# Layer norms on another engine, a later step for the first expert's tokens, and value rows in sets of 32 partitions

**Trace summary.** One profiled execution on the slowest core, in us unless ns is written; L12 is line 12 of the kernel. 1 busy time (PEld: TensorE's weight loads), 2 busy tenths in 40 slices (PEclk: granted clock), 3 DMA queues, 4 the chain that ended last, 5 costly groups with the idle time before them and its releaser, 6 DMA issues.

```text
span 1744.1 us, 46463 instructions
## 1 busy us (share of the span) xinstructions
PE 1569.0 (90%) x17414; PEld 1253.7 (72%) x17414; DVE 983.6 (56%) x1929; ACT 989.4 (57%) x1700; POOL 1107.8 (64%) x876
## 2 busy tenths in 40 slices
PE   3479999999999999999999999999999999999997
PEld 3357777777777777777777777877777777777776
DVE  3344565746547564565656556565555746556553
ACT  2244756656565655656656565665556656565654
POOL 4456666767667575666766666575656756666665
PEclk8579999999999999999999999999999999999999
DMA  3310010100101010010101001010010101001000
GB/s 92 104 31 12 3 41 1 41 2 22 21 1 41 1 32 11 8 35 1 41 2 25 18 1 42 1 35 9 9 34 1 41 2 26 17 2 32 1 7 7
DMA packets 124317, 37.11 MB, mean 21 GB/s; under 512 B 84210, under 2 KB 122100, under 8 KB 124148
## 3 DMA queue, kind: packets, MB, share of 16 engines
q1 hardware_dynamic: 122912, 34.01, 8.5%
q10 hardware_dynamic: 1236, 0.44, 0.1%
HBM read 21.80 MB, written 12.62 MB: 20 GB/s over the span
## 4 chain that ended last, share of the span: by engine, by line
PE 49%; issue 15%; SPq 13%; POOL 9%; DMA 8%; ACT 4%; DVE 1%; ACTq 1%; POOLq 0%; DVEq 0%
PE ring L572 8%; PE ring L574 7%; PE ring L573 7%; DMA v_atr<-vS 6%; PE pair L499 6%; POOL hL L1107 5%; PE y_ps L572 4%; PE y_ps L573 3%; PE y_ps L574 3%; SPq L358 3%; SPq L354 3%; SPq L342 3%; PE ring L567 2%; SPq L362 2%; DMA Vst<-v_atr 1%
## 5 line engine op out<-in xcount | busy, mean ns | idle before, releaser
L1107 POOL TENSOR_TENSOR hL<-sh,hH 128x512 fp32r<-128x512 f32 x512 | 660.2, 1295 | 438.7 <-ACT hH L753 434.1
L1011 DVE TENSOR_TENSOR sh<-sh,ring 128x512 f32<-128x512 f32 x512 | 347.0, 680 | 353.4 <-PE ring L574 280.6
L788 ACT ACTIVATE sh<-ring 128x512 f32<-128x512 f32 x512 | 307.7, 601 | 404.0 <-PE ring L574 348.0
L753 ACT CAST hH<-sh 128x512 fp32r<-128x512 f32 x512 | 315.8, 617 | 20.5 <-DVE sh L1011 20.5
L572 PE MATMUL ring<-xsH,wH 128*128 128x512 f32 x512 | 221.5, 433 | 34.2 <-issue 20.2
L572 PE MATMUL y_ps<-hH,wH 128*128 128x512 f32 x512 | 216.0, 422 | 22.2 <-issue 11.9
L572 PE MATMUL ring<-x2H,wH 128*128 128x512 f32 x512 | 216.8, 424 | 0.0
L573 PE MATMUL y_ps<-hL,wH 128*128 128x512 f32 x512 | 202.7, 396 | 0.0
L574 PE MATMUL ring<-xsH,wL 128*128 128x512 f32 x512 | 201.4, 393 | 1.3 <-issue 1.3
L573 PE MATMUL ring<-x2L,wH 128*128 128x512 f32 x512 | 202.4, 395 | 0.0
L574 PE MATMUL y_ps<-hH,wL 128*128 128x512 f32 x512 | 201.9, 394 | 0.0
(11 more groups left out here) (132 smaller groups left out, 2486.2 us busy)
## 6 DMA issues: line engine op xcount, KB each, us to landing
x_in<-in_x SPq DMA_DIRECT2D x16, 256.0 KB, 3.7
v_loc<-vS SPq DMA_DIRECT2D x64, 64.0 KB
Vst<-v_loc SPq DMA_DIRECT2D x128, 32.0 KB, 2.1
out<-yo SPq DMA_DIRECT2D x16, 256.0 KB, 2.3
Vst<-v_atr SPq DMA_DIRECT2D x128, 24.0 KB, 1.9
v_atr<-vS SPq DMA_DIRECT2D x32, 86.0 KB
sh<-in_w_gate SPq DMA_DIRECT2D x8, 256.0 KB, 4.4
sh<-in_w_up SPq DMA_DIRECT2D x8, 256.0 KB, 3.1
```

Of the source, the lines that this page charges most:

```text
L753: sc.copy(hH[:, n % 4, :], sh[:, n % 4, :]).then_inc(hH_ready, 1)
L788: sc.activation(sh[:, n % 4, :], ring[GATE_BANK[n % FC]][:, :], ACT.Silu).then_inc(silu_ready, 1)
L1011: ve.tensor_tensor(sh[:, n % 4, :], sh[:, n % 4, :], ring[UP_BANK[n % FC]][:, :], ALU.mult)\
L1107: po.tensor_tensor(hL[:, n % 4, :], sh[:, n % 4, :], hH[:, n % 4, :].bitcast(F32), ALU.subtract)\
```

**Starting point.**

| | before |
| --- | --- |
| time, median of 3 runs | 1742.58 us (1741.39 to 1742.66) |
| the profiled execution's own time / its span | 1745.95 us / 1744.1 us |
| TensorE matmuls busy | 1569.0 us, 90% |
| VectorE busy | 983.6 us, 56% |
| ScalarE busy | 989.4 us, 57% |
| GpSimd busy | 1107.8 us, 64% |
| granted TensorE clock, mean | 0.971 of full speed |
| DMA | 37.11 MB, 21 GB/s on average |

**Reference program.**

```
att   = (softmax attention in chunks of 16 neighbouring tokens
         + the same in chunks of 16 tokens taken at stride 3) @ Wo.T + bo   # 16 heads of 8
x     = layernorm(x + att)
x     = layernorm(x + softmax((x Wxq + bxq)(ctx Wxk + bxk)^T / sqrt(128)) (ctx Wxv + bxv))
p     = softmax(x w_router);  q = softmax(x w_gating / 0.1);  cw = p q / (sum(p q) + 1e-9)
ffn   = sum over 8 experts of cw_e * ((silu(x Wgate_e) * (x Wup_e)) Wdown_e)  # 128 -> 512 -> 128
out   = layernorm(x + ffn)
layernorm(x) = (x - mean) / sqrt(var + 1e-5)
```

**Modification.** The three layer norms' last step, (x - mean) * rstd, moves from VectorE to ScalarE as an activation with a scale and a bias per row; GpSimd makes the bias, -mean * rstd, with two more small operations per norm. The first expert's scaled tokens of the next group leave the chunk loop: they become steps (xs0, xs1) of the table, and their transposes go to the second bank of the router's pair of banks instead of a bank of the ring. The value rows are stored in sets of 32 partitions each: the four local sets, and three strided ones without their tails, with the rest of the strided blocks read from the last local set, whose rows are padded. Local and strided loads wait for separate semaphores and are split in two halves each. The table AT has other chunks and places for many steps.

```diff
-LOC_DMAS = WIN * QUAD
-ATR_DMAS = 2 * WIN * QUAD
-ROW_DMAS = NLOC + DIL
+PARTS = ((NLOC + DIL, 0, 0), (NLOC + DIL, 1, 1), (NBLK - 1, 2, 1))
+LOC_DMAS = (WIN + len(PARTS)) * QUAD
+ATR_DMAS = WIN * QUAD
...
 AT = {
-    "PE": {("xt",): (0, 0), ("qk",): (1, 0), ("vn",): (2, 0), ("sc_last",): (2, 1), ("sc", 0): (2, 1),
-        ("sc", 1): (3, 0), ("sc", 2): (4, 1), ("sc", 3): (5, 1), ("av", 0, 0): (10, 2), ("av", 0, 1): (12, 1),
-        ("av", 1, 0): (13, 0), ("av", 1, 1): (13, 2), ("kv",): (14, 1), ("wo",): (14, 1), ("x1t",): (18, 0),
-        ("qx",): (19, 1), ("sx",): (20, 0), ("pt",): (21, 0), ("ax",): (22, 1), ("x2t",): (26, 0), ("rt",): (27, 0)},
-    "ACT": {("xt",): (0, 0), ("kp",): (0, 0), ("qk",): (1, 2), ("vn",): (2, 1), ("exps", 0): (4, 0),
-        ("exps", 1): (9, 2), ("oc",): (13, 0), ("kv",): (14, 0), ("x1t",): (18, 1), ("qx",): (18, 2),
-        ("ex",): (20, 2), ("pt",): (21, 2), ("x2t",): (26, 0), ("cw",): (27, 0)},
-    "DVE": {("qk",): (0, 1), ("k2",): (1, 2), ("sc_last",): (2, 1), ("sm", 0): (3, 0), ("rs", 0): (4, 1),
-        ("sm", 1): (6, 2), ("tr", 0): (9, 1), ("rs", 1): (10, 0), ("tr", 1): (11, 0), ("ot",): (13, 2),
-        ("wo",): (15, 0), ("ln1",): (16, 1), ("sx",): (19, 2), ("pt",): (20, 1), ("ax",): (22, 2),
-        ("ln2",): (25, 0), ("rt",): (27, 0), ("cw2",): (28, 0)},
-    "POOL": {("xt",): (0, 1), ("qe_last",): (1, 2), ("qe", 0): (2, 0), ("qe", 1): (2, 0), ("qe", 2): (2, 1),
-        ("qe", 3): (3, 1), ("nm", 0): (7, 2), ("nm", 1): (9, 2), ("pow1",): (14, 1), ("x1t",): (17, 2),
-        ("pow2",): (23, 2)},
-    "SP": {("vs",): (2, 1), ("xl",): (2, 2), ("vd", "L"): (3, 1), ("vd", "A"): (5, 1), ("st",): (25, 0)}}
+    "PE": {("xt",): (0, 0), ("qk",): (1, 0), ("vn",): (2, 0), ("sc_last",): (2, 1), ("sc", 0): (4, 1),
+        ("sc", 1): (4, 1), ("sc", 2): (6, 1), ("sc", 3): (6, 1), ("av", 0, 0): (11, 2), ("av", 0, 1): (11, 2),
+        ("av", 1, 0): (13, 0), ("av", 1, 1): (13, 0), ("kv",): (13, 1), ("wo",): (14, 1), ("x1t",): (18, 2),
+        ("qx",): (19, 1), ("sx",): (20, 0), ("pt",): (21, 2), ("ax",): (22, 1), ("x2t",): (25, 2), ("rt",): (27, 0),
+        ("xs0",): (31, 1)},
+    "ACT": {("xt",): (0, 0), ("kp",): (0, 0), ("qk",): (1, 2), ("vn",): (2, 0), ("exps", 0): (5, 1),
+        ("exps", 1): (10, 1), ("oc",): (12, 0), ("kv",): (15, 0), ("ln1",): (17, 1), ("x1t",): (18, 1),
+        ("qx",): (18, 1), ("ex",): (20, 0), ("pt",): (21, 0), ("ln2",): (24, 1), ("x2t",): (26, 0),
+        ("cw",): (27, 0), ("xs0",): (31, 1)},
+    "DVE": {("qk",): (0, 1), ("k2",): (1, 2), ("sc_last",): (3, 2), ("sm", 0): (5, 0), ("rs", 0): (5, 1),
+        ("sm", 1): (7, 1), ("tr", 0): (10, 1), ("rs", 1): (11, 0), ("tr", 1): (11, 2), ("ot",): (13, 1),
+        ("wo",): (14, 1), ("sx",): (19, 2), ("pt",): (21, 0), ("ax",): (22, 1), ("rt",): (26, 2), ("cw2",): (27, 2),
+        ("xs0",): (31, 1)},
+    "POOL": {("xt",): (0, 1), ("qe_last",): (1, 2), ("qe", 0): (2, 0), ("qe", 1): (2, 0), ("qe", 2): (4, 0),
+        ("qe", 3): (4, 1), ("nm", 0): (5, 2), ("nm", 1): (10, 1), ("pow1",): (14, 1), ("x1t",): (16, 0),
+        ("pow2",): (23, 1), ("xs0",): (28, 1), ("xs1",): (30, 2)},
+    "SP": {("xl",): (0, 1), ("vs",): (1, 1), ("vd", "L", 0): (1, 1), ("vd", "L", 1): (4, 1), ("vd", "A", 0): (7, 1),
+        ("vd", "A", 1): (7, 1), ("st",): (16, 2)}}
...
+        xs0_ps = pair[PAIR["rt"]][:, 1, :]
...
-        v_loc = nc.dram_tensor("v_loc", [NLOC, T, BLK, P], F32, kind="Internal").ap()
-        v_atr = nc.dram_tensor("v_atr", [DIL, T, PADT // DIL, P], F32, kind="Internal").ap()
-
-        params_in, rows_out = sem("params_in"), sem("rows_out")
...
+                            sp.dma_start(v_loc[j, :, 0:BLK].rearrange("b k c -> k b c"), vS[BLK * j:BLK * (j + 1)])\
+                                .then_inc(loc_out, 16)
                         for r in range(DIL):
-                            n = len(range(r, P, DIL))
-                            sp.dma_start(v_atr[r, :, 0:n].rearrange("b k c -> k b c"), vS[r:P:DIL]).then_inc(rows_out, 16)
+                            sp.dma_start(v_atr[r].rearrange("b k c -> k b c"), vS[r:r + DIL * (BLK - 1) + 1:DIL])\
+                                .then_inc(atr_out, 16)
...
+                        which, s = args
+                        if which == "L" and s == 0:
                             if not first:
                                 sp.wait_ge(pair_done[PAIR["av"]], done_at("av", g - 1))
-                        for s in range(WIN):
-                            for y in range(QUAD):
-                                at = CHUNK * (QUAD * s + y)
-                                own, cut = slice(at, at + CHUNK), slice(BLK * y, BLK * (y + 1))
-                                if which == "L":
-                                    sp.dma_start(Vst[own, 0:NLOC, :, y, :].rearrange("p j b c -> p (j b) c"),
-                                                 v_loc[:, :, CHUNK * s:CHUNK * (s + 1), cut]
-                                                 .rearrange("j b k c -> k (j b) c")).then_inc(vloc_in, 16)
-                                    continue
+                            sp.wait_ge(loc_out, 16 * NLOC * (g + 1) + 16)
+                        elif which == "A" and s == 0:
+                            sp.wait_ge(atr_out, 16 * DIL * (g + 1))
+                        for y in range(QUAD):
+                            at = CHUNK * (QUAD * s + y)
+                            own, cut = slice(at, at + CHUNK), slice(BLK * y, BLK * (y + 1))
+                            if which == "L":
+                                sp.dma_start(Vst[own, 0:NLOC, :, y, :].rearrange("p j b c -> p (j b) c"),
+                                             v_loc[:, :, CHUNK * s:CHUNK * (s + 1), cut]
+                                             .rearrange("j b k c -> k (j b) c")).then_inc(vloc_in, 16)
+                                for j, r, half in PARTS:
+                                    if half == s:
+                                        sp.dma_start(Vst[own, j, :, y, :],
+                                                     v_loc[NLOC - 1, :, r:r + DIL * (CHUNK - 1) + 1:DIL, cut]
+                                                     .rearrange("b k c -> k b c")).then_inc(vloc_in, 16)
+                            else:
                                 sp.dma_start(Vst[own, NLOC:NLOC + DIL, :, y, :].rearrange("p j b c -> p (j b) c"),
                                              v_atr[:, :, CHUNK * s:CHUNK * (s + 1), cut]
                                              .rearrange("r b k c -> k (r b) c")).then_inc(vatr_in, 16)
-                                if s == 0:
-                                    sp.dma_start(Vst[own, NLOC + DIL, :, y, :],
-                                                 v_atr[0, :, BLK:, cut].rearrange("b k c -> k b c")).then_inc(vatr_in, 16)
-                                else:
...
+                    elif name == "xs0":
+
+                        scaled_tokens(g, 0, xs0_ps)
...
-                        if c == 3:
-                            pe.wait_ge(xsH_ready, E * f + e + (1 if e + 1 == E and after is None else 2))
-                            pe.wait_ge(xsL_ready, E * f + e + (1 if e + 1 == E and after is None else 2))
+                        if c == 3 and e + 1 < E:
+                            pe.wait_ge(xsH_ready, E * f + e + 2)
+                            pe.wait_ge(xsL_ready, E * f + e + 2)
+                        elif c == 3:
+                            pe.wait_ge(h_ready, NCH * f + n - 2)
...
-                        if c == 1:
+                        if c == 1 and e + 1 < E:
                             pe.wait_ge(h_ready, NCH * f + n)
-                            if e + 1 < E:
-                                scaled_tokens(f, e + 1)
-                            elif after is not None:
-                                scaled_tokens(after, 0)
+                            scaled_tokens(f, e + 1, xs_ps)
...
+            def normalise(dst, r, rs, sh_):
+                for b in range(T):
+                    ins = sc.activation(dst[:, b, :], r[:, b, :], ACT.Identity, bias=sh_[:, b:b + 1], scale=rs[:, b:b + 1])
+                return ins
...
+                    elif name == "ln1":
+                        act.wait_ge(rstd_ready, 2 * g + 1)
+                        normalise(x1, r1, rstd, shift).then_inc(x1_ready, 1)
+                    elif name == "ln2":
+                        act.wait_ge(rstd_ready, 2 * g + 2)
+                        if not first:
+                            act.wait_ge(pair_done[PAIR["x2t"]], done_at("x2t", g - 1))
+                        act.wait_ge(xs_ready, E * g)
+                        normalise(x2, r2, rstd, shift).then_inc(x2_ready, 1)
...
-                    if n % FC == 2:
-                        if n // FC + 1 < E:
-                            scaled_high(f, n // FC + 1)
-                        elif after is not None:
-                            scaled_high(after, 0)
```

(132 more changed lines are left out.)

7 lines of the change are left out of this document (removed).

**Predicted.** The prediction took TensorE, busy nearly all the time, as the bound: four waits of 4.0 us per group make 60 us over fifteen overlapped groups, two thirds counted, 40 us, giving 1703 us, range 1668 to 1743 us.

**Effect.** The edit saved 0.69% of the run time.

| | before | after |
| --- | --- | --- |
| median of the timed runs | 1742.62 us | 1727.83 us (1724.91 to 1735.56, 8 runs) |
| ratio to before, 95% interval | | 0.9931 (0.9906 to 0.9955) |
| profiled execution's own time / span | 1745.95 / 1744.1 us | 1724.91 / 1723.1 us |
| granted TensorE clock, mean | 0.971 | 0.943 |

The change made the kernel 0.7% faster, 14.8 us, where 40 us had been forecast. These are TensorE's waits after, in the same 900 us as the earlier trace rows.

What follows compares the result with a forecast made beforehand.

Steps and rivals of the forecast that it cites:

- all four listed waits of TensorE: TensorE's waits for scaled tokens, VectorE's product, value loads and GpSimd's low half: 4.0 us per group, 60 us if all removed.
- the first expert's scaled tokens: TensorE's wait at the router chain's end, about 1.2 us per group; transposes two chunks later in their own bank should remove it.
- VectorE's product behind the third norm: TensorE's wait of about 1.0 us per group; four norm operations of 1.27 us leave VectorE, at most 2.8 us on ScalarE.
- the strided value loads: TensorE's wait of 1.0 us per group; even sets, earlier loads and later products with values should cover it.
- GpSimd's low half: TensorE's wait, four times in the 900 us window, about 0.8 us per group, counted among the waits removed.
- the long bursts of small value products run two at a time: On TensorE, one reason the path is tight and only about two thirds of 60 us, 40 us, is counted.
- three tight places: Added GpSimd norm operations, the first expert's cast and subtraction, and paired value bursts; reasons for counting 40 of 60 us.
- the first expert's cast or subtraction: Both now fall just before the next group's first up product, making the path tight; no size of its own.
- the added operations: Two more small GpSimd operations per norm, at most 0.61 us each by the nearest multiply.
- The forecast's ceiling of 60 us: All four TensorE waits removed over fifteen overlapped groups, 4.0 us per group.
- The strongest way to the other side: TensorE waits 2.35 us for GpSimd plus 2.4 us for norm operations every group, adding 0.75 us net: about 1754 us.
- GpSimd's late scaling for the second expert: On GpSimd after TensorE's late transposes: 1.05 us scaling and 1.30 us low half, 2.35 us TensorE might wait per group.

Runs made afterwards that it cites:

- run 192: Not a follow-up run: the words say that TensorE had run 192 value products of 16 columns before it stood still.

**Why the prediction was wrong.**

The forecast was faster, by 40 us, to 1703 us; the kernel became 14.8 us faster, to 1727.8 us. The direction was right, and the time lies inside the range of 1668 to 1743 us, but the gain is little more than a third of the forecast one.

- **What the change removes: right for three waits of four.** The forecast took all four listed waits of TensorE, 4.0 us per group or 60 us in all, as what could be won. For three of them, 3.2 us per group, it said how they would go: 1.2 us for the first expert's scaled tokens, 1.0 us for VectorE's product behind the third norm, 1.0 us for the strided value loads. In the trace after, all three are gone. The fourth, 0.8 us for GpSimd's low half, was counted in without a reason, and it stayed: it is the gap at the loop's jump (below). With the third norm alone put back on VectorE (in a schedule whose bursts stand apart) TensorE waited for VectorE again, 3.6 us per group, and the kernel took 1771.1 instead of 1671.0 us. That edit also makes VectorE wait 2.0 us for GpSimd, and behind TensorE's wait of 2.86 us the granted clock was 0.50 for 6.8 us, so it bounds the worth of the move from above. The loads' wait needed no new stores: with only the bursts of value products later, in the kernel before, it was gone too.

- **What the change gives back: this is the step that failed.** The forecast named "the long bursts of small value products run two at a time" as one of three tight places and took a third of the gain, 20 us, for all of them without a price of its own. The other two cost little: no wait for the first expert's cast or subtraction is in the list after, and the added operations were short (below). The main cause of the small gain is this joining. With nothing but the four bursts set apart again, and three neighbouring steps moved with them, the new kernel took 1671.0 us: 4.3% less than the 1744.4 us before, and 57 us less than the change as made. With only the three neighbours moved it took 1727.8 us, no change. With the bursts joined in the kernel before, and nothing else changed, it took 1811.7 us, 67 us more. So the same move costs some 60 us in either kernel, 3.3 us per group by the traces. The forecast's ceiling of 60 us was too low as well: without the joining the gain is 73.3 us, as gaps too short to be listed went too (see the sum).

- **How joining costs.** Part is waiting: behind 192 and behind 160 products of a pair of bursts TensorE stands still for 1.74 and 1.30 us with nothing in the profile that it waits for, 26.9 us in 900 us against 15.9 us with the bursts apart. The larger part is the clock. In the 13 us behind the first pair the granted clock is 0.67 on average: it changes between the levels 2.4 GHz (1.00 in the rows) and 1.2 GHz (0.50). At the lower one expert products start 0.43 us apart instead of 0.23 us; with the bursts apart the clock is 1.00 over the same work. Before the clock fell, TensorE had run 192 value products of 16 columns and then stood still; in the group shown the fall came in that standstill of 1.74 us. The Trainium skill, "TensorE: Matmul & The Clock Gate", section "What's actually happening", says that the clock passes half of the pulses or all of them depending on how busy the engine has been; by that rule, the trace agrees, with 0.43 and 0.23 us. Of the 3.3 us per group, about 2.5 us are the slower clock (expert products 1.4 us, value products 0.5 us, others 0.7 us) and the rest the stalls, net of a new 0.5 us wait for VectorE. A standstill can do it without a burst: with the third norm on VectorE the clock was 0.50 from 863.6 to 870.4 us behind a wait of 2.86 us with no value products near. Whether a burst without a stall would bring the clock down, no run shows.

- **The strongest way to the other side: not what happened.** The forecast priced GpSimd's late scaling for the second expert, with the low half behind it, at 2.35 us per group, and the norms' added operations at 2.4 us, together more than the gain. A wait of 2.0 us per group does stand against GpSimd's low half in the trace, but with that scaling moved behind the low half it stayed at 1.9 us and the kernel took 1723.1 us, 4.8 us less, with overlapping intervals. The low half that the waiting product needs was done 2.7 us before it started (918.90 and 921.64 us). The gap stands at the loop's jump on TensorE: it is there at all 13 jumps back, and absent where the loop is entered and where it is left, without a jump. It is there before as well, half of it as "issue", 1.66 us per pass against 2.03 us after. The small operations that the norms add on GpSimd took 0.20 us each, where the bound was 0.61 us.

- **The sum.** By waits alone, the change gains 3.2 us per group of removed waits and 0.2 us of a small one, and gives back 0.4 us at the loop's jump and 1.35 us more of "issue" waits around the bursts (14.8 against 26.9 us over nine groups): 1.65 us less. The slower clock comes on top, by an estimate from the same traces 1.3 us for expert products (6.5 more slow ones, 0.2 us each) and 0.5 us for value products, while the other products took as long as before. The period still fell by 1.4 us, from 104.43 to 103.07 us, so some 1.5 us per group went in gaps too short to be listed. Why they went stays open.

**What to carry to other kernels.**

When a schedule moves steps, price the stretch that the moved steps make, not only the waits that they leave: on TensorE a long run of small products, with the stalls in it, can cost time through the clock behind it (about 2.5 us per group here), and no wait row shows that. Compare the granted clock and the distance of equal products before and after, and try such runs short, with large products between them: here that was worth 57 us. A wait that names an engine long done is another wait: check the end of the work it names, and look at whether the gap stands at a loop's jump.

**What the runs showed of the hardware.**

- With the bursts apart, bursts of 128 to 144 small value products among expert products left the clock at 1.00 (832 to 849 us). With the bursts joined in pairs of 272 the granted clock fell to 0.50 in both kernels, although TensorE stood still only 1.5 to 1.9 us in such a pair: in the groups shown it fell in the standstill behind 192 products in the new kernel, and behind all 272 in the kernel before.
- The clock fell behind standstills outside joined bursts, too: behind a wait of 2.86 us in the kernel with the third norm on VectorE, and in the kernel before, at 674.6 us, behind a stall of 1.52 us that followed the last of the separate bursts.
- At each of the 13 jumps back of the loop TensorE stands still for 1.7 to 2.4 us in the kernel after, and at the entry into the loop and the exit from it, without a jump, not at all. The Trainium skill, "Runtime: NRT & Kernel Launch", section "Instruction fetch mechanics", says that a taken branch whose target lies outside the pages fetched ahead stalls the engine until the target's page is fetched. The trace agrees so far that the gap is only at the jumps; that it is a fetch, no run here shows.
- Four VectorE operations of 128x128 took 6.00 us beside GpSimd's operations of 1.05, 1.29 and twice 1.9 us: 1.05, 1.33, 1.93 and 1.93 us, each about as long as the one beside it. The median of the same operation in the first two norms of the kernel before was 0.34 us; as an activation on ScalarE it took 0.485 us in the third norm of the kernel after. The Trainium skill, "SBUF — State Buffer", section "Who interferes with whom", says that VectorE and GpSimd share a pair of ports, that a VectorE instruction in a mode that uses this pair (tensor_scalar can be in one) contends for it with GpSimd, that whichever issues first holds it for its whole instruction while the other waits, and that ScalarE waits for neither; the trace agrees with these numbers, and which mode these operations ran in, no run here shows.
